# A fused gated block on one core: the 64-row products of the down projection packed to 128 rows, both norms' statistics as row sums on ScalarE, all engines' orders new

**Profiler page.** One profiled execution on the slowest core, in us unless ns is written; L12 is line 12 of the kernel. 1 busy time (PEld: TensorE's weight loads), 2 busy tenths in 40 slices (PEclk: granted clock), 3 DMA queues, 4 the chain that ended last, 5 costly groups with the idle time before them and its releaser, 6 DMA issues. The chain is left out here.

```text
span 2038.2 us, 50187 instructions
## 1 busy us (share of the span) xinstructions
PE 1930.9 (95%) x18360; PEld 1682.5 (83%) x18360; DVE 1817.0 (89%) x3118; ACT 1240.5 (61%) x2772; POOL 1273.5 (62%) x1740
## 2 busy tenths in 40 slices
PE   1579999999999999999999999999999999999996
PEld 1457888888888888888888888888888888888875
DVE  6248999999999999999999999999999999999986
ACT  1356666666666666666666666666666666666541
POOL 2236766766676667667666766676676667666541
PEclk9689999999999999999999999999999999999997
DMA  2566556655655565566556545655564565456300
GB/s 86 111 132 124 112 111 121 123 115 111 127 119 111 118 126 118 111 121 123 113 113 123 123 110 117 127 115 113 121 123 115 112 126 121 108 118 117 64 22 21
DMA packets 206468, 226.31 MB, mean 111 GB/s; under 512 B 27280, under 2 KB 193680, under 8 KB 193936
## 3 DMA queue, kind: packets, MB, share of 16 engines
q1 hardware_dynamic: 199696, 221.53, 52.3%
q10 hardware_dynamic: 6528, 1.57, 0.4%
HBM read 154.34 MB, written 67.11 MB: 109 GB/s over the span
## 5 line engine op out<-in xcount | busy, mean ns | idle before, releaser
L874 PE MATMUL ring<-wguT,xqT 128*128 128x512 f32 (+1 forms) x2304 | 553.1, 384 | 2.3 <-DVE xqT L694 2.3
L874 PEld LDWEIGHTS ring<-wguT,xqT 128*128 128x128 f32 x2304 | 410.4, 189 | 65.5 <-DVE xqT L694 3.1
L874 PE MATMUL ring<-wdT,hqT 128*128 128x256 f32 (+1 forms) x2304 | 331.6, 293 | 6.8 <-DVE hqT L694 6.8
L584 ACT ACTIVATE pr<-st_bank 128x512 f32<-128x512 f32 x512 | 309.8, 605 | 36.2 <-PE st_bank L937 33.6
L750 DVE TENSOR_REDUCE mneg<-s_bank 128x8 f32<-128x1024 f32 x256 | 306.6, 1198 | 27.2 <-PE s_bank L967 27.0
L874 PEld LDWEIGHTS ring<-wdT,hqT 128*128 128x128 f32 (+1 forms) x2304 | 291.9, 190 | 25.4 <-DVE hqT L694 7.3
L462 POOL TENSOR_TENSOR h<-u,yh 128x192 f32<-128x192 f32 x128 | 85.7, 669 | 226.2 <-DVE u L734 226.0
L937 PE MATMUL st_bank<-qs,ks 99*128 99x128 bf16 x2048 | 202.3, 221 | 15.6 <-DMA qs<-mT 7.7
L458 POOL TENSOR_TENSOR h<-u,yh 128x512 f32<-128x512 f32 x128 | 193.4, 1511 | 27.2 <-DVE u L729 18.2
L937 PEld LDWEIGHTS st_bank<-qs,ks 99*128 99x128 bf16 x2048 | 142.3, 98 | 53.7 <-issue 23.4
L466 POOL TENSOR_SCALAR qx_s<-qx_amax 128x32 f32<-128x32 f32 x64 | 101.8, 1591 | 123.8 <-DVE qx_amax L671 123.8
(11 more groups left out here) (126 smaller groups left out, 4519.4 us busy)
## 6 DMA issues: line engine op xcount, KB each, us to landing
ks<-k_scr SPq DMA_DIRECT2D x384, 128.0 KB, 7.3
q_scr<-qparts SPq DMA_DIRECT2D x384, 64.0 KB
k_scr<-kparts SPq DMA_DIRECT2D x384, 64.0 KB
qs<-q_scr SPq DMA_DIRECT2D x64, 384.0 KB, 4.8
x_in<-in_x_dram SPq DMA_DIRECT2D x64, 256.0 KB, 2.9
c_in<-in_ctx_dram SPq DMA_DIRECT2D x64, 256.0 KB, 8.6
qs<-q_scr SPq DMA_DIRECT2D x64, 256.0 KB, 5.5
x<-in_x_dram SPq DMA_DIRECT2D x64, 256.0 KB, 2.7
```

The source lines that it names most:

```text
L584: nc.scalar.activation(pr[:, n % PR_BUFS], st_bank[:].rearrange("p (h t) -> p h t", h=4), ACT.Exp).then_inc(p_ready, 1)
L874: ins = pe.matmul(dst, lhs[a][k], rhs[b][k], start=(k == 0 and i == 0), stop=(k == n - 1 and i == 2))
```

**Timings so far.**

| what | value |
|---|---|
| median of three runs | 2037.91 us (2037.82 to 2042.29) |
| the profiled execution, its own time | 2040.05 us |
| its span in the trace | 2038.2 us |
| PE (TensorE matmul) busy | 1930.9 us, 95%, 18360 instructions |
| PEld (weight loads) busy | 1682.5 us, 83% |
| DVE (VectorE) busy | 1817.0 us, 89%, 3118 instructions |
| ACT (ScalarE) busy | 1240.5 us, 61%, 2772 instructions |
| POOL (GpSimd) busy | 1273.5 us, 62%, 1740 instructions |
| DMA | 226.31 MB, mean 111 GB/s |

**Reference program.**

```python
x = x + tanh(g_xattn) * attention(layernorm(x), ctx, ctx)     # 16 heads of 16, W_q..W_o with biases
x = x + tanh(g_ffn) * ffn(layernorm(x))

def layernorm(x): return (x - mean(x)) / sqrt(var(x) + 1e-5)
def fp4_linear(x, w): return einsum('bsk,nk->bsn', fp4(x), fp4(w))   # blocks of 16, scale = max|block| / 6
def ffn(x):                                                       # hidden width 704 = 5 * 128 + 64
    h = silu(fp4_linear(x, w_gate)) * fp4_linear(x, w_up)
    return fp4_linear(h, w_down)
```

**Modification.**

- `down`: the 64-row tail of the contraction. The upper half of the last tile of `hqT[0]` (rows 64 to 127) now holds the high part a second time, that of `wdT[0]` the weights' low part, and the upper half of `hqT[1]` zeros. Two matmuls over 128 rows stand for three over 64, and they come first. ScalarE writes the second copy, one more 64x256 activation in each group.
- `max_T`: the bf16 tile that is turned has 128 columns (80 of them zero) in place of 48.
- Statistics: `bn_stats` and `bn_aggr` leave VectorE. ScalarE makes the row sum by an Identity activation with `accum_out`, GpSimd turns it into minus the mean, ScalarE sums the squares of the centred values, GpSimd makes the scale and shift. Eight 128x256 activations more in each group.
- The order of the parts on all five engines and of the transfer issues, the order of the bank uses and the depth (9 to 8) are new.

```diff
-DEPTH = 9
+DEPTH = 8
-        mparts = sb("mparts", [P, BATCHES, MAX_ROWS, HEADS], BF16)
+        mparts = sb("mparts", [P, BATCHES, P // HEADS, HEADS], BF16)
...
-            def scale_and_shift(g, aggregated, steps, mean_var, var, minus, rs, sh, applied):
-                pool.wait_ge(aggregated, 4 * g + 4)
-                nc.gpsimd.tensor_scalar(var[:], mean_var[:, :, 1], LN_EPS, None, ALU.add).then_inc(steps, 1)
-                nc.gpsimd.tensor_tensor(minus[:], mean_var[:, :, 0], minus_one[:], ALU.mult).then_inc(steps, 1)
+            def minus_mean(g, sums, minus, summed, steps):
+                pool.wait_ge(summed, 4 * g + 2)
+                nc.gpsimd.tensor_scalar(minus[:], sums[:], -1.0 / D, None, ALU.mult).then_inc(steps, 1)
+            def scale_of_squares(g, squares, var, minus, rs, sh, summed, steps, applied):
+                pool.wait_ge(summed, 4 * g + 4)
+                nc.gpsimd.tensor_scalar(var[:], squares[:], 1.0 / D, LN_EPS, ALU.mult, ALU.add).then_inc(steps, 1)
...
+            def sums(g, x, scrap, total, summed, steps, transposed):
+                wait_from(act, steps, 4 * (g - 1) + 1)
+                wait_from(act, transposed, g)
+                for b in range(BATCHES):
+                    nc.scalar.activation(scrap[:, b], x[:, b], ACT.Identity, accum_out=total[:, b:b + 1]).then_inc(summed, 1)
+            def squares(g, x, scrap, total, minus, summed, steps):
+                act.wait_ge(steps, 4 * g + 1)
+                for b in range(BATCHES):
+                    nc.scalar.activation(scrap[:, b], x[:, b], ACT.Square, bias=minus[:, b:b + 1], accum_out=total[:, b:b + 1])\
+                        .then_inc(summed, 1)
...
                 for k, n, rows_ in hidden_tiles(c):
                     nc.scalar.activation(hqT[0][0:rows_, k:k + n, :], hidden_psum(c, k, n)[0:rows_], ACT.Identity).then_inc(hqT_hi, 1)
+                if c == 2:
+                    nc.scalar.activation(hqT[0][LAST:P, KF - 1, :], hidden_psum(c, KF - 1, 1)[0:LAST, 0], ACT.Identity).then_inc(hqT_hi, 1)
...
-            def statistics(src, st, steps, g):
-                for b in range(BATCHES):
-                    dve.bn_stats(st[:, b], src[:, b]).then_inc(steps, 1)
-            def aggregate(st, mean_var, steps, scaled, g):
-                dve.wait_ge(steps, 4 * g + 2)
-                wait_from(dve, scaled, 4 * g)
-                for b in range(BATCHES):
-                    dve.bn_aggr(mean_var[:, b], st[:, b]).then_inc(steps, 1)
...
             def down(g, b, it):
...
-                lhs = [[t[0:(P if k < KF - 1 else LAST), k, b * SEQ:(b + 1) * SEQ] for k in range(KF)] for t in hqT]
-                rhs = [[t[0:(P if k < KF - 1 else LAST), k, :] for k in range(KF)] for t in wdT]
-                product(bank(DN)[:, b * D:(b + 1) * D], lhs, rhs).then_inc(down_ps, 1)
+                dst = bank(DN)[:, b * D:(b + 1) * D]
+                for part in range(2):
+                    pe.matmul(dst, hqT[part][:, KF - 1, b * SEQ:(b + 1) * SEQ], wdT[0][:, KF - 1, :], start=(part == 0), stop=False)
+                lhs = [[t[:, k, b * SEQ:(b + 1) * SEQ] for k in range(KF - 1)] for t in hqT]
+                rhs = [[t[:, k, :] for k in range(KF - 1)] for t in wdT]
+                product(dst, lhs, rhs, False).then_inc(down_ps, 1)
...
-                pe.transpose(pv_bank[0:MAX_ROWS * HEADS, 0:SEQ // 2].bitcast(BF16), mparts[:, b].rearrange("p t h -> p (t h)"),
+                pe.transpose(pv_bank[:, 0:SEQ // 2].bitcast(BF16), mparts[:, b].rearrange("p t h -> p (t h)"),
                              identb[:]).then_inc(mT_ps, 1)
```

More of the change, by code:

```diff
@@ L237, in flamingo_block @@
                 (1, cT_lo, 1, 1),
+                (6, gu_read, 4, 4),
+                (1, qf_ready, 4, 4),
                 (8, o_ready, 1, 1),
-                (1, xnT_lo, 1, 1),
-                (6, gu_read, 4, 4),
                 (7, hqT_lo, 4, 1),
-                (1, qf_ready, 4, 4)]
-        OT0, HT1, KP, OT1, XQT, VP, AT, HT2, GU0, GU1, OP, GU2, GU3, GU4, CT, DN, XNT, GU5, HT0, QP = range(20)
+                (7, hqT_lo, 4, 2),
+                (4, attn_ready, 2, 1),
+                (1, kf_ready, 4, 4),
+                (4, attn_ready, 2, 2),
+                (5, xqT_lo, 1, 1),
+                (1, v_ready, 1, 1),
+                (7, hqT_lo, 4, 4),
+                (4, aT_lo, 1, 1),
+                (5, gu_read, 4, 1),
+                (5, gu_act, 8, 2),
+                (4, x1_ready, 1, 1),
+                (5, gu_read, 4, 2)]
+        XNT, GU3, GU4, CT, GU5, QP, DN, HT0, HT1, OT0, KP, OT1, XQT, VP, HT2, AT, GU0, GU1, OP, GU2 = range(20)
         GU_USE = [GU0, GU1, GU2, GU3, GU4, GU5]
@@ L280, in weight_tiles @@
                     b = ring[:, len(tiles) % 4, :]
-                    tiles.append((lambda part, k=k, col=col, w=w: wguT[part][:, k, col:col + w], b[:, 0:w], P,
+                    hi, lo = (wguT[part][:, k, col:col + w] for part in range(2))
+                    tiles.append(([(hi, b[:, 0:w])], [(lo, hi, b[:, 0:w])],
                                   [(b[:, t * P:(t + 1) * P], gu[:, col // P + t, k * P:(k + 1) * P]) for t in range(w // P)],
@@ L378, in _ @@
             for it in range(ITERS):
[L379 to L384, removed]
+                if (g := group(it, 0)) is not None:
+                    load_x(g)
                 if (g := group(it, 2)) is not None:
                     send_k(g, 0)
+                if (g := group(it, 0)) is not None:
+                    load_c(g)
+                if (g := group(it, 2)) is not None:
+                    send_k(g, 1)
                 if (g := group(it, 2)) is not None:
@@ L398, in _ @@
                     load_ops(g)
-                if (g := group(it, 0)) is not None:
-                    load_c(g)
+                if (g := group(it, 1)) is not None:
+                    send_q(g, 0)
+                if (g := group(it, 8)) is not None:
+                    store(g)
+                if (g := group(it, 4)) is not None:
+                    load_residual(g)
             for r in range(X1_BUFS):
@@ L494, in _ @@
[L494 to L497, removed]
+                if (g := group(it, 6)) is not None:
+                    product_C(g, 0)
                 if (g := group(it, 5)) is not None:
                     block_scale(qx, xq_steps, g)
-                if (g := group(it, 3)) is not None:
+                if (g := group(it, 0)) is not None:
+                    minus_mean(g, sum1, neg, ln1, ln1_scale)
@@ new lines, in _ @@
+                if (g := group(it, 6)) is not None:
+                    product_A(g, 1)
+                if (g := group(it, 6)) is not None:
+                    product_C(g, 1)
+                if (g := group(it, 3)) is not None:
+                    split_max(g, 1)
+                if (g := group(it, 1)) is not None:
+                    split_1(qf, qparts, q_split, g, qf_ready)
+                if (g := group(it, 0)) is not None:
+                    scale_of_squares(g, squares1, var_e, neg, rstd, shift, ln1, ln1_scale, xn_ready)
@@ new lines, in _ @@
+                if (g := group(it, 1)) is not None:
+                    split_1(kf, kparts, k_split, g, kf_ready)
+                if (g := group(it, 1)) is not None:
+                    split_2(qf, qparts, q_split, g)
+                if (g := group(it, 6)) is not None:
+                    block_scale(qh, hq_steps, g)
+                if (g := group(it, 4)) is not None:
+                    add_bias(g)
+                if (g := group(it, 1)) is not None:
+                    split_2(kf, kparts, k_split, g)
@@ L501, in _ @@
+                if (g := group(it, 5)) is not None:
+                    product_A(g, 0)
+                if (g := group(it, 4)) is not None:
+                    minus_mean(g, sum2, neg2, ln2, ln2_scale)
+                if (g := group(it, 2)) is not None:
                     split_max(g, 0)
-                if (g := group(it, 6)) is not None:
-                    product_C(g, 0)
+                if (g := group(it, 4)) is not None:
+                    scale_of_squares(g, squares2, var_e2, neg2, rstd2, shift2, ln2, ln2_scale, xn2_ready)
@@ L511, in _ @@
             nc.scalar.activation(xnT[0][:, :, 0:P], bv_t[:].unsqueeze(2).broadcast_to([P, KD, P]), ACT.Identity).then_inc(bias_v, 1)
-            for n, (dst, psum, rows_, _, _) in enumerate(weight_tiles()):
+            for n, (highs, _, _, _) in enumerate(weight_tiles()):
                 act.wait_ge(w_ps, n + 1)
-                nc.scalar.activation(dst(0)[0:rows_], psum[0:rows_], ACT.Identity).then_inc(w_hi, 1)
+                for hi, psum in highs:
+                    nc.scalar.activation(hi, psum, ACT.Identity).then_inc(w_hi, 1)
+            nc.scalar.activation(hqT[1][LAST:P, KF - 1, :], ident[LAST:P, 0:1].broadcast_to([LAST, TOK]), ACT.Identity, scale=0.0)\
+                .then_inc(w_zero, 1)
             act.wait_ge(bias_v, 4)
@@ L637, in _ @@
                 if (g := group(it, 4)) is not None:
```

(213 more changed lines are left out.)

228 lines of the change are left out of this document (28 added, 200 removed).

**After the run.** New time over old: 0.9908, so faster.

The changed kernel takes 2021.38 us (median) beside 2039.16 us of the kernel before: ratio 0.9908, 95% interval [0.9895, 0.9921]. It is faster by about 18 us, where 74 were forecast. One of its four runs took 3609.34 us and is not in the ratio (the other three took 2019.6 to 2021.67 us), and nothing here explains it.

The account below looks back on a forecast made before the run. TensorE was taken to bound the kernel: 0.84 us (down tail) plus 0.32 us (transposes) make 1.16 of 29.4 us an iteration, 74 us over 64 groups; waits and shorter pipeline cancel, so 2038 - 74 = 1964 us, range 1940 to 1998.

Parts of the forecast that it names:

- TensorE bounds the kernel before, so its work is what counts: Mid-run, TensorE is busy all 200 us of a window; only work taken off it counts, 74 us in all.
- The narrow tail of the down projection: Down projection on TensorE: seventeen full matmuls save 0.42 us per product, twice in a group, 0.84 us.
- the narrow transposed tile: Four transposes ahead of the 48-column tile on TensorE: 0.59 us becomes 0.43, saving 0.32 us a group.
- What leaves VectorE is worth nothing by itself: VectorE, busy 187 of 200 us, loses the statistics; this alone was to gain nothing.
- The step that failed: TensorE's 107 us idle: a few us back from one stage less, a few lost to new-order waits, taken to cancel.
- The shorter pipeline: Start and end of the run, where TensorE mostly idles: one stage less may give back a few us.
- The strongest way to slower: ScalarE, late clearing PSUM banks through norm chain and sums, sets a 30 us iteration: about 2075 us; slower by over 0.3%: 0.07.

Follow-up runs that it names:

- the filled tiles alone: Kernel before, its order, depth and statistics kept, with the packed down projection, second copy of the tail and 128-column tile: 1970.67 us, ratio 0.9665.

**Why the prediction was wrong, and where it was right.**

It forecast 1964 us (1940 to 1998), and 2021.38 was measured; the direction was right, the gain four times too large. The main cause of the measured outcome: the filled tiles alone take the kernel from 2037.4 to 1970.7 us, and the new order of parts gives most of that back, since it makes TensorE wait on VectorE in two places, and VectorE in turn behind TensorE and GpSimd. With the whole change a full iteration takes 29.22 us, with the filled tiles alone 28.36: 48 us over 56 iterations. The first result comes 12.8 us later and the pipeline runs out 10.0 us faster, which nearly cancels.

- **TensorE bounds the kernel before, so its work is what counts: right.** The narrow tail of the down projection and the narrow transposed tile were put at 1.16 us of an iteration, 74 us in all. With these tiles alone an iteration lost 1.14 us (29.50 to 28.36) and the kernel 66.7 us (to 1970.7). That the sum came so close is partly luck. The two down products gave 0.60 us in that kernel (from 2.50 us each to 2.31 and 2.09), where 0.84 were forecast; in the whole change a down product does take 2.04 us. The small tile gave more than the 0.32 us forecast for it, about 0.49, because the forecast counted only what runs ahead of it, and by four transposes both times. The transposes ahead of one of a group's two tiles went from 0.59 to 0.44 us, and the tile itself from 0.16 to 0.02; the score products ahead of the other went from 0.32 to 0.23 us, and that tile from 0.17 to 0.06. The Trainium skill, TensorEngine Tiling (Array Packing), Key Properties, says that changing the tiling mode drains the engine; the 0.15 us that vanish ahead of the narrow tile would fit it, though no run here shows that a 48-column tile is a mode of its own, or looks at a drain by itself.
- **"What leaves VectorE is worth nothing by itself": the runs agree, without isolating it.** The full iteration of the changed kernel, with three parts of its order moved so that the waits are gone (two on VectorE, one on GpSimd), takes 28.45 us; with the statistics still on VectorE in the old order and the filled tiles it takes 28.36. Nor did VectorE become freer in the changed kernel: 186.81 of 200 us busy, 187.24 before. Of about 2 us an iteration that the statistics took, 1.8 came back as two longer instructions: one bf16 step of the quantisation took 1137 ns (282 before), one step over 1408 columns 2606 ns (1699 before).
- **The step that failed: that the waits of the new order cost a few us and cancel against the shorter pipeline.** The full iterations of the changed kernel take 48 us more than those with the filled tiles alone, and three moves in its order, told below, win 43.5 of these back. VectorE's last addition, which waits 1.22 us for the down product, stands ahead of seven steps that TensorE's next turn of x needs, and one of these is held up by a GpSimd instruction. So down product, addition, quantisation, turn of x and the next down product form a closed loop of 29.21 us, and that is the iteration. Moving the addition behind three of the steps gave 2004.7 us; moving the GpSimd instruction gave 2004.0 us; both together 2005.7 us. That the two don't add showed a second loop: a 2.37 us quantisation step that starts just behind a GpSimd product, and the gate after it that frees a PSUM bank for TensorE. With the residual addition put in front of that step as well, the step took 1.62 us and the kernel 1985.4 us, with TensorE busy for the whole window again. That is 36 us less than the change, and 28.45 us a full iteration. No row of the kernel before could show these loops, but the new programs could be read for a wait placed ahead of what TensorE needs next. What the last 4.6 us are is open.
- **The shorter pipeline: a few us at the two ends together, as forecast, but with a later start.** The first result came at 238.9 us, 229.1 before, in spite of one stage less; the run-out, from the 57th result of 64 to the last, took 140.6 us, 153.7 before. That is 3.3 us gained at the two ends together. The filled tiles by themselves gained 6.1 there (226.1 and 150.6 us), so the rest of the change lost 2.8. With the sums cut to two elements the first result came at 235.0 us. What makes up the rest of the late start and the faster run-out is open: depth, order and sums were not separated there. By the two programs, the missing stage is also what put the last addition into the iteration of its own down product, where it waits 59 times in 64 (3 before); no run tests that by itself.
- **The strongest way to slower, ScalarE too full of sums: not what happened.** With the eight sums cut to two elements each, and their count and order kept, the kernel took 2014.3 us, some 6 us less than the change, and TensorE's stand ahead of its turn of x was as long as before.

The Trainium skill bears on the held-up instructions too. Its page SBUF — State Buffer, Who interferes with whom, says that VectorE and GpSimd share a port pair as an exclusive lock, for VectorE instructions with two SBUF inputs or in a two-port mode, and that issue order decides who waits. The traces agree: the 0.28 us step took 1.13 us when a 1.31 us GpSimd subtraction had started 0.33 us ahead of it, and 0.29 us when that subtraction was moved away. That this step, with one input, runs in a two-port mode no trace shows.

**What to carry to other kernels.**

When a change mixes less work on the bounding engine with a new order, price the two apart: here the work was worth 67 us by itself, and the rest of the change, its order above all, took 51 back. In a new order of a software pipeline, look in each engine's program for a part that waits on the bounding engine and stands ahead of parts that the bounding engine needs next; going once around such a loop and adding durations gives a floor for the iteration (29.21 us here, and the iteration took 29.22). If two repairs give the same gain alone and no more together, don't stop: a second loop stands behind the first.

**What the runs showed of the hardware that was not expected.**

- Which of VectorE and GpSimd starts first decides who pays. In the kernel before, GpSimd's addition of the bias began 0.18 us behind VectorE's step over the hidden tile and took 2677 ns (mean), the step 1699 ns. In the changed kernel the step began 0.15 us behind a GpSimd product of 1.29 us and took 2606 ns, and the addition, clear of it, 1284 ns. The order moved the wait to the engine on which TensorE was waiting.
- Each row sum on ScalarE has a second instruction that reads the accumulator. In the changed kernel's groups of ScalarE, busy and mean ns:

```profile
L564 ACT ACTIVATE xn<-x 128x256 f32<-128x256 f32 x68 | 27.9, 410 | 12.9 <-DVE x L800 12.9
...
L564 ACT ACTIVATION_READ_ACCUMULATOR xn<-x 128x1 f32 x68 | 12.7, 187 | 0.0
```
